# Fourth stage of a quantized separable convolution: VectorE quantizes its codes two pairs of steps ahead instead of one

## The diff under test

VectorE's code for the fourth pass handles one pair u per turn. Before, a turn was: first evacuation of pair u-1, lowest of pair u-2, quantize pair u+1, second evacuation of pair u-1, highest of pair u-1. After it, the turn is: first evacuation, lowest, second evacuation, quantize pair u+2, highest. Pairs 0 and 1 are quantized ahead of the loop. The waits, the buffers and the instructions themselves are as before.

```diff
-                ahead = (i, u + 1) if u + 1 < NPAIR else (i + 1, 0) if not last else None
+                ahead = (i, u + 2) if u + 2 < NPAIR else (i + 1, u + 2 - NPAIR) if not last else None
                 if before:
                     dve_evac4(before[0], 2 * before[1])
                 if two_before:
                     lowest4(two_before[1], first and u == 2)
+                if before:
+                    dve_evac4(before[0], 2 * before[1] + 1)
                 if ahead:
                     quant4(*ahead)
                 if before:
-                    dve_evac4(before[0], 2 * before[1] + 1)
                     highest4(*before, first and u == 1)
 
             quant4(0, 0)
+            quant4(0, 1)
             for u in range(NPAIR):
                 dve_pair4(0, u, first=True)
```

## The computation

```python
def fake_quant(x, bits):
    qmax = float(2 ** (bits - 1) - 1)
    scale = jnp.maximum(jnp.max(jnp.abs(x)) / qmax, 1e-08)
    q = jnp.clip(jnp.round(x / scale), -qmax - 1.0, qmax) * scale
    return x + jax.lax.stop_gradient(q - x)

def qconv(x, w, b, groups, pad):
    xq = fake_quant(x, 8)
    wq = fake_quant(w, 4)
    y = jax.lax.conv_general_dilated(xq, wq, window_strides=(1, 1), padding=[(pad, pad), (pad, pad)],
                                     feature_group_count=groups, dimension_numbers=DN)
    return y + b[None, :, None, None]

y = qconv(x, w1, b1, groups=C, pad=1)     # depthwise 3x3
y = qconv(y, p1, pb1, groups=1, pad=0)    # pointwise
y = jax.nn.relu(y)
y = qconv(y, w2, b2, groups=C, pad=1)     # depthwise 3x3
y = qconv(y, p2, pb2, groups=1, pad=0)    # pointwise
return jax.nn.relu(y) + x
```

## Where the time went without the edit

| | before |
|---|---|
| profiled execution | 2692.56 us |
| its span | 2690.8 us |
| busy in 1400 to 1800 us: L920 PE x19135, mean of one | 250.9 us, 325 ns |
| L930 PE x399 | 109.1 us, 382 ns |
| L826 ACT x133 | 217.4 us, 1634 ns |
| L743 ACT x133 | 107.7 us, 810 ns |
| L834 ACT x133 | 64.6 us, 486 ns |
| L667 DVE x67 | 117.1 us, 1748 ns |
| L663 DVE x66 | 116.0 us, 1758 ns |
| L650 DVE x133 | 73.7 us, 554 ns |
| L641 DVE x66 | 70.9 us, 1074 ns |
| 1500 to 1600 us: busy PE, DVE, ACT | 87.91, 89.64, 91.95 us |
| 1500 to 1600 us: granted clock, DMA share, GB/s | 1.00, 0.90, 260 |

### Its profile

One profiled execution on the slowest core, in us unless ns is written; L12 is line 12 of the kernel. 1 busy time (PEld: TensorE's weight loads), 2 busy tenths in 40 slices (PEclk: granted clock), 3 DMA queues, 4 the chain that ended last, 5 costly groups with the idle time before them and its releaser, 6 DMA issues.

```text
span 2690.8 us, 106611 instructions
## 1 busy us (share of the span) xinstructions
PE 1385.5 (51%) x48290; PEld 800.7 (30%) x48290; DVE 1942.7 (72%) x1471; ACT 1432.0 (53%) x1187; POOL 106.5 (4%) x175
## 2 busy tenths in 40 slices
PE   0000037787778577777888888873222222222222
PEld 0000025555455322224555555541010011010010
DVE  8999969787777889996888888986444454444454
ACT  0000027666666588887999999973333333333332
POOL 0000002010111100000000000000000000000000
PEclk9999999898998899998999999995565665565665
DMA  9999979999999678885999999989999999999999
GB/s 392 425 425 425 425 320 411 428 427 412 400 394 400 262 258 283 289 293 161 260 262 259 263 262 261 262 290 376 430 430 430 429 430 429 429 429 430 429 430 409
DMA packets 147631, 972.73 MB, mean 362 GB/s; under 512 B 12944, under 2 KB 13200, under 8 KB 86928
## 3 DMA queue, kind: packets, MB, share of 16 engines
q1 hardware_dynamic: 126864, 745.85, 73.5%
q10 hardware_dynamic: 20736, 226.50, 20.0%
HBM read 670.31 MB, written 301.99 MB: 361 GB/s over the span
## 4 chain that ended last, share of the span: by engine, by line
DMA 52%; PE 18%; DVE 18%; issue 6%; ACT 5%; SPq 1%; DVEq 0%; ACTq 0%; POOL 0%; POOLq 0%
DMA arena<-x 25%; DMA arena<-ints 24%; PE psum L920 7%; DVE arena L667 6%; DVE arena L641 3%; DVE arena L712 3%; PE psum L930 3%; PE psum L906 3%; DMA out<-arena 2%; DVE col L494 2%; PE psum L971 2%; ACT arena L795 2%; ACT arena L757 2%; PE psum L966 2%; PE psum L967 2%
## 5 line engine op out<-in xcount | busy, mean ns | idle before, releaser
L906 PE MATMUL psum<-arena,diag_pair 32*64 32x384 f16 x18432 | 424.7, 337 | 486.8 <-DVE arena L512 375.3
L862 ACT ACTIVATE arena<-psum,col 128x1536 f32<-128x1536 f32 x192 | 301.4, 1627 | 563.0 <-PE psum L937 483.5
L937 PE MATMUL psum<-arena,pw_mat 128*128 128x384 f16 x768 | 238.3, 468 | 625.6 <-DVE arena L627 554.9
L743 ACT ACTIVATE arena<-psum 128x1536 int16<-128x1536 f32 (+1 forms) x384 | 430.5, 1128 | 190.4 <-PE psum L906 135.3
L906 PEld LDWEIGHTS psum<-arena,diag_pair 32*64 32x64 f16 x18432 | 298.5, 109 | 612.8 <-issue 413.2
L627 DVE TENSOR_SCALAR arena<-arena,col 128x6144 int16<-128x6144 int16 x48 | 90.2, 1880 | 438.1 <-DMA arena<-ints 438.1
L920 PE MATMUL psum<-arena,diag 32*32 32x384 f16 x27648 | 367.7, 328 | 38.1 <-ACT arena L743 27.7
L920 PEld LDWEIGHTS psum<-arena,diag 32*32 32x32 f16 x27648 | 300.7, 88 | 146.3 <-issue 126.0
L494 DVE TENSOR_REDUCE col<-arena 128x1 f32<-128x3072 f32 x96 | 321.7, 3353 | 29.8 <-DMA arena<-x 29.4
L712 DVE TENSOR_TENSOR arena<-arena 128x3072 f32<-128x3072 f32 x96 | 318.0, 3352 | 15.9 <-ACT arena L862 15.9
L826 ACT ACTIVATE arena<-psum,col 128x1536 int16<-128x1536 f32 x192 | 313.8, 1634 | 20.6 <-PE psum L930 13.6
(11 more groups left out here) (84 smaller groups left out, 950.3 us busy)
## 6 DMA issues: line engine op xcount, KB each, us to landing
arena<-x SPq DMA_DIRECT2D x282, 1536.0 KB, 29.3
arena<-ints SPq DMA_DIRECT2D x144, 1536.0 KB, 10.8
out<-arena ACTq DMA_DIRECT2D x96, 1536.0 KB, 14.5
ints<-arena ACTq DMA_DIRECT2D x48, 1536.0 KB, 11.8
ints<-arena SPq DMA_DIRECT2D x192, 384.0 KB, 6.2
pww<-pw_w SPq DMA_DIRECT2D x1, 128.0 KB, 2.2
eye_sb<-eyes SPq DMA_DIRECT2D x1, 80.0 KB, 2.2
dwwq<-dw_q SPq DMA_DIRECT2D x1, 45.0 KB, 2.0
```

What stands on the lines that cost most here:

```text
L743: nc.scalar.activation(dst, psum[:, bank:bank + banks, 0:TE], ACT.Copy, scale=BITS_ONE).then_inc(evacuated, 1)
L862: nc.scalar.activation(dst, src, ACT.Relu, bias=obias, scale=oscale).then_inc(p5_relu, 1)
L906: last = nc.tensor.matmul(dst.rearrange("p (r w) -> p r w", w=W), diag_pair[i * QUAD:(i + 1) * QUAD, 3 * m + kw, :], four_apart(img1_f16, ...
L937: last = nc.tensor.matmul(psum[:, bank + j, 0:TE], pw_mat[:, 1, :], src, start=True, stop=True)
```

## Forecast, written ahead of the run

The prediction took TensorE and ScalarE's handovers as the bound, with a small VectorE delay: 5.68 to 5.80 us a pair. Counting 0.28 us of 0.34 us for 96 pairs gave 27 us off, so 2668 us, range 2659 to 2684.

## Measured

The edit hardly moved the run time (-0.43%).

| | before | after |
|---|---|---|
| median of 7 runs each | 2695.91 us | 2685.37 us (2678.49 to 2696.98) |
| ratio to before | | 0.9957, 95% interval 0.9943 to 0.9971 |
| profiled execution | 2692.56 us | 2696.98 us |
| fourth pass, first to last L650 | 1221.5 to 1811.2: 589.7 us | 1234.8 to 1815.6: 580.8 us |
| four steps of a steady chunk, each from one two-group evacuation (L743, after L745) to the next | 3.13, 2.94, 3.14, 2.84: 12.04 us | 2.97, 3.00, 2.89, 2.92: 11.78 us |

The account below looks back on a forecast made before the run.

Parts of the forecast that it names:

- 5.74 us a pair of steps: Fourth pass: a pair's expected length after the change, stated as 5.68 to 5.80 us, against 6.0 us before.
- the ring of TensorE and ScalarE: Fourth pass: evacuation, convolution and their handovers bound every step at 2.84 us once no product waits for codes.
- The wait for the codes: Fourth pass, product: about 0.45 us lost in every pair, 31.3 us over 66 pairs; writing codes a pair earlier removes it.
- The quantization in VectorE's idle time: Fourth pass, VectorE: the 1.07 us quantization moves to where it idled about 0.6 us a pair before its highest.
- The bare ring: Fourth pass, TensorE and ScalarE: 0.81, 0.11, 1.89 and 0.03 us make the 2.84 us step without the codes wait.
- VectorE's late first evacuation: Fourth pass: it starts some 0.3 us after its convolution ends and holds the following convolution by 0.1 us at most.
- VectorE's lateness as a correction only: Fourth pass: VectorE's delay only lowers the gain, with 0.28 us of 0.34 us a pair counted.
- DMA: Fourth pass: busy 0.90, it moves the same bytes in 5% less time, about 0.95, which should still fit.
- The rival: Fourth pass: VectorE delays first evacuations beyond the gain, net loss 0.1 us a pair, 2705 us; chance of slower 0.03.

## Looking back

### Why the prediction was right in direction and too large in size

The gain is small because two rings of engines that wait for each other lie above the 5.74 us a pair of steps that was counted. The one that binds goes through VectorE and takes 5.97 and 5.81 us for the two pairs of a chunk of four steps, together the measured 11.78 us. Right under it, the ring of TensorE and ScalarE takes 5.91 and 5.72 us, and not 5.68 us twice. In the sum of the prediction, this second ring is the term that was mis-sized.

**The wait for the codes: right.** The prediction said that the product waits 0.45 us in every pair for codes that VectorE quantizes too late, and that quantizing them two pairs ahead ends it. After the change no product waits for them, and the two steps of a chunk that had waited fell from 3.13 and 3.14 to 2.97 and 2.89 us.

**The quantization in VectorE's idle time: right.** It was said to fit where VectorE had idled about 0.6 us ahead of its running highest. With the codes two pairs ahead but quantized at the old place that idle time is still there (28.6 us over 55 waits in 380 us), a chunk of four steps takes 11.93 us and the kernel 2692.17 us; at the new place 11.78 us and 2685.37 us. Before the change a chunk took 12.04 us.

**The bare ring as the length of every step once the wait is gone: wrong, and the largest miss of the sum.** The prediction took the ring of TensorE and ScalarE (evacuation 0.81 us, 0.11 us, convolution 1.89 us, 0.03 us) for the bound of every step: 2.84 us, 5.68 us a pair, 11.36 us a chunk of four steps. But with VectorE out of the way, by half of its running highest left out or by a quarter of it moved, a chunk still takes 11.62 us, in steps of 2.97, 2.94, 2.89 and 2.83 us. These 0.26 us are 12.5 us over 48 chunks, where the gain fell short by 16.5 us (10.5 against 27 us). Three of the four steps have a later start in them. The product behind the back edge (the branch back) of TensorE's loop starts 0.24 us late once a chunk (2.97 us); the wait for codes had hidden that, and with the back edge moved this step fell to 2.83 us. The last convolution of a pass starts 0.20 us after the end of ScalarE's evacuation, not 0.11 us (2.94 us). And ScalarE's evacuation of the first convolution starts 0.10 us after that convolution's end, not 0.03 us (2.89 us). The prediction read a single pair and took its short step of 2.84 us for both kinds; the short step of the other pair, 2.94 us with its start 0.20 us after the evacuation (1611.43 to 1611.63), was in the trace before (L743 is ScalarE's evacuation, L920 the convolution):

```profile
1610.62 0.81 ACT L743 ACTIVATE arena<-psum 128x768 int16<-128x768 f32 x1 [0.18 <-PE psum L920]
...
1611.63 1.89 PE L920 MATMUL psum<-arena,diag 32*32 32x384 f16 x144 [0.30 <-ACT arena L743]
...
1613.56 0.81 ACT L743 ACTIVATE arena<-psum 128x768 int16<-128x768 f32 x1 [0.23 <-PE psum L920]
```

**VectorE's late first evacuation: seen, and only a little too small.** It was to start some 0.3 us after its convolution ends and to hold the next convolution by 0.1 us at most; 0.06 us a pair were counted. It started 0.19 and 0.34 us after, and the steps behind it lost 0.06 and 0.09 us against those with VectorE out of the way, 0.16 us a chunk. That is 7.7 us over 48 chunks, of which 5.8 us had been counted, so this term of the sum was some 2 us too small. About 2 us more lie outside the steady steps, and no run says why.

**VectorE's lateness as a correction only: wrong.** It is a ring of its own, and the one that binds: second evacuation, codes and highest, 3.13 us to the start of the next first evacuation; 0.55 us for that; 0.21 us until the next convolution starts in one pair of a chunk and 0.36 us in the other; 1.89 us of convolution; 0.03 to 0.04 us to the next second evacuation. That is 5.81 and 5.97 us, as measured for the two pairs, where 5.74 us had been counted. VectorE's 3.13 us had been seen rightly, as about 3.2 us; with the 0.11 us seen behind ScalarE's evacuation in place of 0.21 and 0.36 us this ring would be 5.71 us.

That this ring holds the pair is shown by moving a quarter of the highest from one side of the first evacuation to the other, with no work taken away: a chunk went from 11.78 to 11.62 us, and the kernel took 2677.8 us, ratio 0.9932 (0.9907 to 0.9957) to the kernel before. Taking half of the highest away did the same, 11.62 us and 2678.99 us in one run. When instead TensorE's own delay in the step ahead was taken away, that step fell from 2.97 to 2.83 us and the next one, behind VectorE's evacuation, rose from 3.00 to 3.14 us: time won elsewhere in this ring turns into waiting. With VectorE's late evacuation left as it is, a faster TensorE thus gained nothing in this pair, which still took 5.97 us.

**DMA: right, as far as it was put to the test.** It was to have room at a share of about 0.95. Its share rose only from 0.90 to 0.92, and no wait of an engine in the steady pass is for a load. **The rival** that VectorE's lateness costs more than is gained did not come: against the kernel before, the two steps behind the first evacuations lost 0.06 and 0.08 us, the other two gained 0.16 and 0.25 us.

Left open is why the last convolution of a pass starts 0.10 to 0.15 us later behind its evacuation than the second one does, and why ScalarE starts later behind the first convolution than behind the others. The last convolution does so with GpSimd's copy of the edge row replaced by an early fill too (0.36 us after VectorE's evacuation); the wait for that row stood in the code of every kernel measured. What a kernel with the back edge hidden and VectorE's work evened out would take was not tried.

### What to carry to other kernels

Read the step times of a full period, here four steps, before one of them is called the floor: a wait that is taken out can have hidden others. Then add up every other ring that closes through the same buffers, each with its own handovers, and take the longest; a late instruction on a nearly full engine closes such a ring. With alternating duties on one engine, look at how its work is spread between the instructions that others wait for: here a quarter of one operation moved across one evacuation took 0.16 us off a chunk, beside the 0.26 us of the whole change.

### What the runs showed of the hardware

The handover to TensorE was not one number. Where ScalarE's evacuation came last, a convolution started 0.10 to 0.11 us after its recorded end, and the last convolution of a pass 0.20 us. Where VectorE's late evacuation held it up, it started 0.21 us after the recorded end of that one, the last convolution of a pass 0.36 us, and the third one 0.34 us in the kernel that quantizes at the old place. What makes up these differences is not shown.

The back edge of TensorE's loop showed as 0.24 us of idle TensorE with no releaser, once a turn, right behind the 144 matmuls of a convolution. Moved to a place where TensorE idled anyway, it still made that start 0.14 us later. The Trainium skill, page "Advanced Engine Details and Errata", section "Control Flow Timing", gives about 108 ns for a compare-and-branch; the gap of 0.24 us in the trace is longer, and no run here divides it up.

GpSimd's copy of one row took 0.57 us after the change, where it began 0.37 us before the end of VectorE's highest (1605.48, the highest until 1605.85), and 0.35 us with half of the highest left out or a quarter moved, where it did not overlap. The Trainium skill, page "SBUF — State Buffer", section "Who interferes with whom", says that a VectorE instruction with two SBUF inputs contends with a GpSimd instruction that reads SBUF, and calls the port pair that they share an exclusive lock. The trace agrees: the copy ended 0.20 us after the highest, and 0.20 us after it too in the kernel that quantizes at the old place, where it began 0.30 us before the highest ended and took 0.50 us. It cost nothing: without that copy the steps were the same.
